# Maxima carried as two rows of the queries, filler products on TensorE, and a third norm issued earlier

## The edit

The maxima become two more rows of the queries (rows 97 and 98), against two rows of ones in the keys, so `scores_T` is one matmul of 99 rows instead of a matmul of 97 rows and one with `select`. They are turned in two halves of two heads each, into the two banks of the transposed scores; VectorE copies the first half out and ScalarE the second, 3 partitions x 512 elements each. The second half's bank is free when the last exponent of the group before is done. `keep_busy` issues products of the identity with itself, 512 columns each, whose output is overwritten: two ahead of most groups' maxima and up to six ahead of some, and 3 to 5 ahead of some other waits, 72 in all. The first layer's dots write 32 equal columns each instead of one. The gate's tanh and the third norm of the first batch entry are issued earlier on ScalarE. The load of `select` is gone.

```diff
...
 ROWS = BIAS_SLOT + 1
-SLOTS = ROWS + 1
+MAX_ROWS = ROWS + 2
+SLOTS = MAX_ROWS + 1
...
                         for lt in range(NT):
-                            m = nc.tensor.matmul(ps[1][:, ct * KN + k:ct * KN + k + 1],
-                                                 oT[0][:, lt, k, ct * P:(ct + 1) * P], qg[:, lt, 0:1],
-                                                 start=(lt == 0), stop=(lt == 1))
+                            at_ = (ct * VECTOR_K + k) * WIDE
+                            m = nc.tensor.matmul(ps[1][:, at_:at_ + WIDE], oT[0][:, lt, k, ct * P:(ct + 1) * P],
+                                                 qg[:, lt, 0:1].broadcast_to([P, WIDE]), start=(lt == 0), stop=(lt == 1))
                 for lt in range(NT):
...
             eyeB = sb2("eyeB", [P, P], BF16)
-            select = sb2("select", [P, 4, P], BF16)
             VS = [sb2(f"VS{b}", [P, NT, H * VW + HP - VW]) for b in range(OWN)]
             mx = sb2("mx", [P, 2, 4, NT])
-            MB = sb2("MB", [P, 2, NT, 2, 4], BF16)
-            MT_ = sb2("MT", [P, 2, C], BF16)
+            MB = sb2("MB", [P, 2, NT, 4, 4], BF16)
             Pt = o2[:, 0].rearrange("p k t l -> p (k t l)").rearrange("p (s j t c) -> p s j t c", s=2, j=4, t=NT)
...
             film_qk, film_v = KRX[:].rearrange("p f t l -> p (f t l)"), Oh[:, 1]
+
+            def maxima_rows(G, half):
+
+                t, g = divmod(G, 4)
+                h = 4 * g + 2 * half
+                return (QT[t % 2][BIAS_SLOT:MAX_ROWS, h:h + 2, :].rearrange("p h c -> p (h c)"),
+                        ps[ST_BANKS[half]].bitcast(BF16)[BIAS_SLOT:MAX_ROWS, 0:2 * C])
...
                 nc.gpsimd.memset(QB[:].rearrange("p f t h s -> p (f t h) s")[:, :, BIAS_SLOT:BIAS_SLOT + 1], 1.0).then_inc(kb_ok, 1)
-                nc.gpsimd.memset(MT_[:], 0.0).then_inc(kb_ok, 1)
+                nc.gpsimd.memset(MB[:].rearrange("p s t j e -> p (s t j e)"), 1.0).then_inc(kb_ok, 1)
+                for kb in KBS:
+                    nc.gpsimd.memset(kb[:].rearrange("p f t h s -> p (f t h) s")[:, :, ROWS:MAX_ROWS], 1.0).then_inc(kb_ok, 1)
...
                     act.wait_ge(*is_filled("k", n, g))
-                    nc.scalar.activation(key_place(n)[0:ROWS, 4 * g:4 * g + 4, :].rearrange("p h c -> p (h c)"),
-                                         bank_of("k", n, g).bitcast(BF16)[0:ROWS, :], ACT.Copy).then_inc(take("k", n, g), 1)
+                    nc.scalar.activation(key_place(n)[0:MAX_ROWS, 4 * g:4 * g + 4, :].rearrange("p h c -> p (h c)"),
+                                         bank_of("k", n, g).bitcast(BF16)[0:MAX_ROWS, :], ACT.Copy).then_inc(take("k", n, g), 1)
                 def maxima_out(G):
-                    act.wait_ge(mt_ps, G + 1)
-                    nc.scalar.activation(MT_[0:8, G % 2, :], ps[ST_BANKS[0]][0:8, 0:C], ACT.Copy).then_inc(mt_ok, 1)
+                    act.wait_ge(mt_ps, 2 * G + 2)
+                    to, from_ = maxima_rows(G, 1)
+                    nc.scalar.activation(to, from_, ACT.Copy).then_inc(mt_ok, 1)
...
                         keys_out(0, 2)
+                    if G == GROUPS2 - 2:
+                        gate_tanh(0)
                     if to_next(G):
...
                             first_parts("q", t + 1, hf)
+                    if G == GROUPS2 - 1:
+                        third_norm(0)
                     values_out(G)
+                    if G == GROUPS2 - 1:
+                        third_norm_T(0)
                     if to_next(G):
...
                             second_parts(kind, 1, 1)
-                    if t == 3:
-                        if g == 2:
-                            gate_tanh(0)
-                        if g == 3:
-                            third_norm(0)
-                            third_norm_T(0)
...
             def _(pe):
+                def keep_busy(bank, n):
+
+                    for _ in range(n):
+                        nc.tensor.matmul(bank.rearrange("p (a c) -> p a c", a=4), eyeB[:],
+                                         eyeB[:].unsqueeze(1).broadcast_to([P, 4, P]), start=True, stop=True)
+
                 def start_job(*job):
...
                 def queries_and_keys(b, hf):
+                    start_job("qk", b, hf)
                     if hf == 0:
+                        if b:
+                            keep_busy(bank_of("qk", b, hf), 4)
                         pe.wait_ge(*is_taken("x", b))
-                    start_job("qk", b, hf)
                     for tt in range(NT):
...
                     start_job(kind, n, g)
+                    if kind == "q" and (n, g) in ((0, 0), (2, 2)):
+                        keep_busy(bank_of(kind, n, g), 3 if n == 0 else 5)
                     if kind == "q" and n == 0 and g == 1:
...
                     to = bank_of(kind, n, g).bitcast(BF16)
+                    rows = MAX_ROWS if kind == "k" else ROWS
                     for j in range(4):
                         for tt in range(NT):
-                            m = nc.tensor.transpose(to[0:ROWS, j * C + tt * P:j * C + (tt + 1) * P],
-                                                    t[:, g // 2, tt, 4 * (g % 2) + j, 0:ROWS], eyeB[:])
+                            m = nc.tensor.transpose(to[0:rows, j * C + tt * P:j * C + (tt + 1) * P],
+                                                    t[:, g // 2, tt, 4 * (g % 2) + j, 0:rows], eyeB[:])
                     end_job(m, kind, n, g)
...
                     n, h = 4 * G + j, 4 * g + j
+                    if n >= 2:
+                        pe.wait_ge(max_ok, n - 1)
                     if j == 0:
+                        if G == 0 or (t and g == 1):
+                            keep_busy(ps[S_BANKS[0]], 4)
                         pe.wait_ge(*is_taken("q", t, g))
                         pe.wait_ge(*is_taken("k", t, g))
-                    if n >= 2:
-                        pe.wait_ge(max_ok, n - 1)
                     for qt in range(NT):
...
-                def turn_maxima(G):
+                def turn_maxima(G, half):
+                    if G:
+                        pe.wait_ge(Pt_ok, 4 * G - 1 + half)
+                    if half == 0:
+                        keep_busy(ps[ST_BANKS[0]], {0: 4, 1: 6, 3: 4, 8: 6}.get(G, 2))
                     pe.wait_ge(mp_ok, G + 1)
-                    if G:
-                        pe.wait_ge(Pt_ok, 4 * G - 1)
-                    for tt in range(NT):
-                        m = nc.tensor.matmul(ps[ST_BANKS[0]][0:8, tt * P:(tt + 1) * P],
-                                             MB[:, G % 2, tt].rearrange("p s j -> p (s j)"), eyeB[:],
-                                             start=True, stop=True)
+                    to = ps[ST_BANKS[half]].bitcast(BF16)
+                    for j in range(2):
+                        for tt in range(NT):
+                            m = nc.tensor.transpose(to[BIAS_SLOT:MAX_ROWS, j * C + tt * P:j * C + (tt + 1) * P],
+                                                    MB[:, G % 2, tt, 2 * half + j, 0:3], eyeB[:])
                     m.then_inc(mt_ps, 1)
...
                     if j == 0:
-                        pe.wait_ge(mt_ok, G + 1)
+                        pe.wait_ge(mt_ok, 2 * G + 2)
                     if n >= 2:
...
                         to = ps[ST_BANKS[j % 2]][:, kt * C:(kt + 1) * C]
-                        nc.tensor.matmul(to, key_place(t)[0:ROWS, h, kt * P:(kt + 1) * P],
-                                         QT[t % 2][0:ROWS, h, :], start=True, stop=False)
-                        m = nc.tensor.matmul(to, select[:, j, :], MT_[:, G % 2, :], start=False, stop=True)
+                        m = nc.tensor.matmul(to, key_place(t)[0:MAX_ROWS, h, kt * P:(kt + 1) * P],
+                                             QT[t % 2][0:MAX_ROWS, h, :], start=True, stop=True)
                     m.then_inc(ST_ps, 1)
...
                     elif not last:
-                        turn_maxima(G + 1)
+                        turn_maxima(G + 1, 0)
+                    if parts_beside(G):
+                        turn_maxima(G + 1, 1)
                     for n, heads_ in parts_beside(G):
...
                         score_pair(G + 2, 0)
+                    if not last and not to_next(G) and not parts_beside(G):
+                        turn_maxima(G + 1, 1)
                     if G == 0:
...
                     if to_next(G):
-                        turn_maxima(G + 1)
+                        turn_maxima(G + 1, 0)
+                        turn_maxima(G + 1, 1)
                         score_pair(G + 2, 0)
...
                     dve.wait_ge(max_ok, 4 * G + 4)
-                    nc.vector.tensor_copy(MB[:, G % 2, :, 0, :], m).then_inc(mp1_ok, 1)
+                    high, low = MB[:, G % 2, :, :, 1], MB[:, G % 2, :, :, 2]
+                    if G == 0:
+                        dve.wait_ge(kb_ok, 5)
+                    nc.vector.tensor_copy(high, m).then_inc(mp1_ok, 1)
                     dve.wait_ge(mp1_ok, G + 1)
```

(35 more changed lines are left out.)

## The computation

```python
x = rmsnorm(tokens, attn_norm_w)
x = x * (1.0 + 0.1 * jnp.tanh(scale))[:, None, :] + shift[:, None, :]
q, k, v = jnp.split(x @ qkv_w.T + qkv_b, 3, axis=-1)
...
q, k = (apply_rope(q), apply_rope(k))
tokens = tokens + merge_heads(masked_attn(q, k, v, valid)) @ out_w.T + out_b
query = rmsnorm(tokens, sq_norm_w)
src = rmsnorm(seq_tokens, s_norm_w)
...
attended = merge_heads(masked_attn(cq, ck, cv, svalid)) @ mha_out_w.T + mha_out_b
...
gate = jax.nn.sigmoid(jnp.concatenate([tokens, update], axis=-1) @ gate_w.T + gate_b)
```

## Where the time went without the edit

| what | value |
|---|---|
| time before, median of three | 431.92 us |
| the profiled execution's own time | 436.03 us |
| its span, slowest core; all cores | 434.2 us; 424.4 to 434.2 us |
| TensorE matmul busy | 367.0 us (85%), 2220 instructions |
| VectorE / ScalarE busy | 315.8 us (73%) / 274.2 us (63%) |
| granted clock of TensorE, 200 to 230 us | 0.83 |
| 230 to 260, 260 to 290, 290 to 320 us | 0.94, 1.00, 1.00 |
| 320 to 345, 345 to 375 us | 0.86, 1.00 |
| 375 to 434 us (TensorE busy 56.58 of 59 us) | 0.83 |
| DVE busy, 230 to 260 us, 260 to 290 us | 23.65 us, 22.51 us |
| distance of starts of L1532 and L1534, 256 columns, clock 1.00 | 0.11 us |

### Its profile

The page is one execution under the profiler, slowest core; times in us unless marked ns, Lnnn a source line. Parts: engine busy times, 40 slices in busy tenths (PEclk is TensorE's granted clock), DMA queues, the critical chain, the costliest instruction groups (busy, mean ns, idle before and its releaser), DMA issues.

```text
span 434.2 us, 6146 instructions; the slowest of 8 cores (424.4 to 434.2 us)
## 1 busy us (share of the span) xinstructions
PE 367.0 (85%) x2220; PEld 288.4 (66%) x2220; DVE 315.8 (73%) x654; ACT 274.2 (63%) x465; POOL 187.7 (43%) x148
## 2 busy tenths in 40 slices
PE   1779699888988888979977888789878889799997
PEld 0569587666766666757776656567555666588885
DVE  5469289999999999998697979657764854325322
ACT  3742659999999999996374446546545554423331
POOL 0099679999999999853103205100050000101000
PEclk9989999999999999998897999999988999988888
DMA  7969400000000000000700000000000000000000
GB/s 163 322 184 283 155 0 2 0 2 1 0 1 2 0 2 0 1 2 13 242 0 1 2 2 0 2 2 2 2 0 1 2 2 2 0 2 0 24 2 24
DMA packets 7393, 15.63 MB, mean 36 GB/s; under 512 B 1700, under 2 KB 4804, under 8 KB 6724
## 3 DMA queue, kind: packets, MB, share of 16 engines
q1 hardware_dynamic: 5124, 8.41, 6.4%
q0 software_dynamic: 1664, 6.70, 5.3%
q10 hardware_dynamic: 576, 0.14, 0.2%
HBM read 14.85 MB, written 0.52 MB: 35 GB/s over the span
## 4 chain that ended last, share of the span: by engine, by line
PE 33%; DVE 13%; ACT 4%; issue 3%; DVEq 0%
PE bank L1617 8%; DVE mx L1994 5%; PE bank L179 5%; PE bank L1631 4%; PE bank L1546 3%; PE bank L1493 3%; PE bank L1507 2%; PE bank L1601 2%; DVE oT L1983 2%; PE bank L1674 1%; PE bank L1532 1%; PE bank L1464 1%; PE bank L1450 1%; PE bank L1534 1%; DVE MB L2001 1%
## 5 line engine op out<-in xcount | busy, mean ns | idle before, releaser
L633 PE MATMUL bank<-D,Fw 128*128 128x256 f32 x256 | 62.6, 387 | 13.1 <-ACT od L498 11.9
L409 POOL TENSOR_TENSOR y<-y,o 128x1024 f32<-128x1024 f32 x28 | 66.6, 2380 | 3.0 <-ACT y L503 2.6
L633 PEld LDWEIGHTS bank<-D,Fw 128*128 128x128 f32 x256 | 46.3, 190 | 28.7 <-issue 23.5
L397 POOL TENSOR_TENSOR Fw<-Fh,wT 128x1024 f32<-128x1024 f32 x32 | 61.5, 1925 | 4.9 <-PE bank L639 3.0
L639 PE MATMUL bank<-D,Fw 128*128 128x256 f32 x256 | 61.5, 383 | 1.6 <-DVE so L847 1.1
L1149 POOL TENSOR_TENSOR rstd<-mse,mhalf 128x2 f32<-128x2 f32 x6 | 4.3, 722 | 128.2 <-DVE mse L2074 70.3
L639 PEld LDWEIGHTS bank<-D,Fw 128*128 128x128 f32 x256 | 47.8, 190 | 11.7 <-DVE so L847 5.6
L1296 ACT ACTIVATE o<-bank 128x512 f32<-128x512 f32 x64 | 37.6, 595 | 26.1 <-PE bank L1534 23.9
L513 ACT ACTIVATE y<-y 128x2048 f32<-128x2048 f32 x28 | 53.3, 1904 | 0.0
L1994 DVE TENSOR_REDUCE mx<-bank 128x2 f32<-128x512 f32 x64 | 41.2, 684 | 13.2 <-PE bank L1507 12.5
L829 DVE SCALAR_TENSOR_TENSOR y<-bank,q_half,od 128x1024 f32<-128x1024 f32 x32 | 40.8, 1274 | 8.8 <-PE bank L639 8.8
(11 more groups left out here) (311 smaller groups left out, 747.0 us busy)
## 6 DMA issues: line engine op xcount, KB each, us to landing
o<-in_xT SPq DMA_DIRECT2D x3, 1024.0 KB, 14.3
w_gu<-in_gu_wT POOLq DMA_DIRECT2D x1, 2048.0 KB, 16.6
o<-in_xT SPq DMA_DIRECT2D x2, 512.0 KB, 7.1
w_down<-in_down_wT SPq DMA_DIRECT2D x1, 1024.0 KB, 11.9
w_min<-in_mha_in_wT POOLq DMA_DIRECT2D x1, 768.0 KB, 6.0
w_qkv<-in_qkv_wT POOLq DMA_DIRECT2D x1, 768.0 KB, 10.0
y<-in_film_wT SPq DMA_DIRECT2D x1, 512.0 KB, 13.1
src<-in_fside POOLq DMA_DIRECT2D x2, 256.0 KB, 6.4
```

Source lines behind the costliest of these rows:

```text
L397: nc.gpsimd.tensor_tensor(Fw[:, n % FILTERS], Fh[:].unsqueeze(2).broadcast_to([P, NT, GK, P]), wT[:, :, k0:k0 + GK, b].unsqueeze(3).broadc ...
L409: nc.gpsimd.tensor_tensor(o_place(n, 1).rearrange("p (k c) -> p k c", k=GK), y[:, 1, n % RING, :].rearrange("p (k c) -> p k c", k=GK), XT[ ...
L633: m = nc.tensor.matmul(odd_bank[:, k * C:(k + 1) * C], Fw[:, n % FILTERS, 1, k, :], D[:, b, 1, :], start=True, stop=True)
```

## Timing with the edit

The kernel now needs 1.5% more time.

The kernel became slower: 440.38 us, the median of four runs (438.33 to 466.94), against 431.92 us of the kernel before. The ratio is 1.0149, with a 95% interval of 1.0105 to 1.0193, or 6.4 us more. It leaves out the run of 466.94 us, in which four cores had mean clocks of 0.81 to 0.87, as cores 0 and 1 of the profiled execution of before had 0.81 through most of the feed-forward part, which took them 60 us and five of the other six cores 51.4 us.

A forecast was written before the change was run, and what follows sets the result against it. No one engine bounds it: the chain alternates between VectorE's maxima and TensorE's matmuls, whose clock falls between. 431.9 - 4 - 4 - 1 + 2.5 + 1.5 + 0.5 gives 427.4 us, taken as 427.0, range 421.0 to 432.0 us.

The forecast's parts named there:

- What of the identity products doesn't fit into waits: Filler matmuls mostly fit the 9.7 us TensorE idles before the turned maxima; the rest adds 0.5 us.
- The products with `select`: 128 matmuls, 14 us of TensorE, mostly in gaps set by exponents and maxima; dropping them saves 4 us.
- The clock: Filler keeps TensorE's clock up: 2.5 us back around slow value and projection matmuls, 1.5 us at 200 to 240 us.
- VectorE's copies: Sixteen new copies of half the maxima, 0.38 us each, 6 us in all, of which 2.5 us meets the chain.
- The wait of the second half for the last exponent: Second half's turn waits for the group's last exponent, about 0.1 us in most groups, adding 1.5 us in sum.
- The third norm: Its 0.80 us moves under the values' matmuls, saving about 1 us.
- The last stage: At clock 0.83 with TensorE busy all through and no waits to fill, expected unchanged.
- The way to the other side: Copies and wait on the chain in all groups (8 us), clock falls, filler delays: 435 us; slower given 0.11.

## Afterwards

### Why the prediction was wrong

The main cause of the 6.4 us: the change gave up 128 matmuls that were hardly on the chain of waits, and put onto it a longer exchange of the maxima in each of the 16 groups and, in some of them, batches of identity products queued in front of work that was ready. Without the identity products the changed kernel took 435.41 us against 432.62 us, ratio 1.0075 instead of 1.0149, so they are about half of it, 3.2 us. The other half is the longer exchange, less 1.4 us that the third norm gained. With TensorE's work restored, no identity batches, a clock of 0.99 against 0.97 and no added wait, the stretch from the first exponent to the last still took 142.1 us on one core, instead of 137.3 us before the change; in its groups at the full clock the difference was 0.36 us each.

- **What of the identity products doesn't fit into waits, said to cost 0.5 us.** This step failed, and it was the furthest off. On core 0, in the 13 of 16 groups that have the full clock with and without the products, they cost 5.5 us. The 9.7 us that TensorE idled ahead of the turned maxima was read as room for most of them. The 32 that stand there cost nothing that can be measured (434.94 us with them alone, 435.41 us with none). The 40 others, in batches ahead of parts and scores and as additions to a few of the 32, are the rest of the 72. Three of these batches were followed through, and they stood where the inputs were ready or would have been before the batch ended; TensorE's queue does them first, and the five ahead of the queries' parts hold the chain for 1.19 us.
- **The products with `select`, said to give 4 us.** This step failed too. It took their share of the chain for time that would go. With these products left out of the old kernel, and with them the maxima in the exponents, it took 437.34 us, a ratio of 1.0104: slower. In the ten groups where the clock was full in both, 1.4 us went, and the mean clock in the attentions fell from 0.97 to 0.90; the larger part of the loss, 3.7 us, lay behind the attentions, where the clock fell for 10 us. In the changed kernel, which keeps its clock there, putting 128 products of the same size back took it from 435.41 to 437.91 us in one pair of runs and from 436.34 to 436.15 us in another, so leaving them out gained 2.5 us in the one and nothing in the other. A chain's share by line says who worked last, not what would happen without that work: exponents at 0.6 us a head and maxima at 0.65 us set the pace beside them.
- **The clock, said to give 4 us.** Half right: the fall that was aimed at went, but others came, and the mean clock in the attentions of core 0 was 0.97 before and after. 2.5 us of it were expected from a stretch at 322 us, where TensorE ran at 1.2 GHz before the change. Its value and projection matmuls went from 1.87 and 3.49 us to 1.00 and 1.94 us, and with the identity products alone added to the old kernel its group took 10.4 us instead of 13.2, but that kernel took 433.91 us, ratio 1.0023. The changed kernel without identity products took 10.8 us for this group on four cores when the second half's bank was another, so not all of this gain is theirs. The other 1.5 us were expected at 200 to 240 us and didn't come: the first exponent started no earlier. Against the changed kernel without them the products gave back 3.3 us, in three groups of core 0. A new fall came, 275 to 290 us at 0.77 on core 0, where it had been 1.00; no core of the changed kernel without identity products kept its clock in that group, and three of eight did with 128 products put back for those with `select`. So their removal has a part in it; how large is open.
- **VectorE's copies, said to meet the chain for 2.5 us.** The priced step was not the one that cost. A copy took 0.43 us (0.38 us was the estimate), but only two of the sixteen are on the chain, 0.9 us. What grew is the rest of the exchange, eight turns instead of two: TensorE's turns hold 7.2 us of the chain instead of 2.4 us with work restored and without the added wait, and ScalarE's copy, 0.59 us instead of 0.36 us, holds another 3.0 us (in the changed kernel as it is, 8.4 us of turns and almost nothing of ScalarE's copies). In one group followed through, the turns alone delay all that comes behind by 0.43 us. The 4.8 us that are left when wait, identity batches and missing work are taken out are put down to this exchange. No run put the old exchange back alone, nor one of its parts, and shares of a chain don't tell what each costs.
- **The wait of the second half for the last exponent, said to be 1.5 us.** Shown in part: 143.4 us with the wait and 142.1 us without, 1.3 us, where TensorE's work was restored; without that work the same edit, which also moves turns and adds a wait, gained nothing (435.41 us with the wait, 436.34 us without).
- **The third norm, said to give 1 us.** It held: from the end of the last exponent to the first feed-forward matmul it was 4.1 us before and 2.7 us in the change without identity products, 1.4 us less.
- **The last stage, said to be unchanged.** It held: 51.4 us on five cores of the kernel before, and 51.4 or 51.5 us on all eight after.

The way to the other side that the prediction named was VectorE's copies and the second half's wait on the chain in all sixteen groups, the clock falling as before, and a queue of delaying products. The last of these happened. The copies and the wait were not what made the exchange long, and the clock's fall at 322 us was mended and another came.

### What to carry to other kernels

Filler for TensorE's clock belongs directly ahead of a wait that the trace shows on that very queue, and no longer than that wait; here even the 32 that stood so gained nothing that could be measured, and the others have to be judged by whether the next instruction's inputs are ready. Where a kernel's granted clock falls in stretches, matmuls that are off the chain can be worth what they do for the clock, so try leaving them out before paying for their removal with longer turns and copies, and look for the clock behind the edited part too. In an exchange between engines that recurs in each group, count each hop's instructions, not the bytes: 0.3 to 0.4 us per group is about 5 us in sixteen.

### What the hardware showed that was not expected

- With 14 us of matmuls left out of it, the old kernel ran 1.0% slower (437.34 us), at a mean clock of 0.90 instead of 0.97 in the attentions; its cores agreed in this, all between 431.9 and 436.1 us. On all eight cores the clock also stood at 0.50 for 10 us right behind the attentions, where it had been 1.00 on seven cores of the kernel before. Ahead of that fall, 362 to 374 us on core 0, TensorE was busy for 9.35 us of 12, where the kernel before, which kept its clock, was busy for 10.43 us in the same 12 us of its program. The Trainium skill's page "TensorE: Matmul & The Clock Gate", section "HAM oscillation — how this bites in real kernels", tells of idle gaps that let the array fall to 1.2 GHz. There the gaps are waits for DMA, and here they are waits for VectorE and ScalarE, the longest of them 1.2, 1.0 and 0.9 us.
- Cores of one execution, which run the same program, differ in where the clock falls: before the change, the second group took 11.1 to 11.3 us on cores 0, 1, 3 and 5, and 14.0 us on the others. A kernel's time is that of its slowest core, so a fall that only some cores have counts in full.
